# RWKV macaron block: phase 0's v stage placed ahead of phase 1's k stage

**Profile.** How to read it: one execution, slowest core, us unless ns; L and a number is a source line. 1 busy time by engine, 2 the same in 40 slices (tenths; PEclk the granted TensorE clock), 3 DMA queues, 4 the chain that set the end, 5 groups by cost and what they waited for, 6 DMA issues and landing times.

```text
span 1138.6 us, 18567 instructions; the slowest of 8 cores (1137.1 to 1138.6 us)
## 1 busy us (share of the span) xinstructions
PE 1120.8 (98%) x5318; PEld 517.9 (45%) x5318; DVE 882.7 (78%) x1422; ACT 723.5 (64%) x1105; POOL 359.7 (32%) x516
## 2 busy tenths in 40 slices
PE   6999999999999999999999999999999999999998
PEld 3554444444444444444444444444444444444443
DVE  6686999865867889986587788987756978999643
ACT  5647787874566468685556648787464655878821
POOL 5452664601011245650111017472001101737100
PEclk8999999999999999999999999999999999999999
DMA  9994520224421010113441102011434100102211
GB/s 184 176 162 75 75 38 11 39 83 123 149 44 38 1 32 7 38 24 112 107 148 38 20 1 38 1 38 38 157 89 125 30 10 1 38 1 38 57 56 74
DMA packets 106370, 71.51 MB, mean 63 GB/s; under 512 B 90784, under 2 KB 90784, under 8 KB 106272
## 3 DMA queue, kind: packets, MB, share of 16 engines
q1 hardware_dynamic: 97632, 53.55, 18.8%
q0 software_dynamic: 8640, 16.78, 9.1%
HBM read 46.19 MB, written 16.78 MB: 55 GB/s over the span
## 4 chain that ended last, share of the span: by engine, by line
PE 96%; DMA 1%; ACT 1%; DVE 1%; issue 1%; POOL 0%; SPq 0%; DVEq 0%; ACTq 0%; POOLq 0%
PE G L435 46%; PE G L448 19%; PE G L450 19%; PE G L617 4%; PE G L615 4%; PE G L466 2%; PE TD L617 1%; PE TD L615 1%; DMA R<-x 1%; PE G L582 0%; PE TD L417 0%; ACT X L1142 0%; DVE X L760 0%; POOL fwvt_s L1307 0%; ACT wot_s L1133 0%
## 5 line engine op out<-in xcount | busy, mean ns | idle before, releaser
L716 DVE SCALAR_TENSOR_TENSOR X<-zfm,small,X 128x512 bf16<-128x512 bf16 x432 | 312.8, 761 | 27.4 <-ACT X L1090 27.1
L1090 ACT ACTIVATE X<-zfm,cst_s 128x512 bf16<-128x512 bf16 x432 | 278.0, 709 | 0.2
L435 PE MATMUL G<-X,fwkt_s 128*128 128x512 bf16 x928 | 202.9, 379 | 0.0
L1322 POOL TENSOR_SCALAR small<-small 128x1 f32<-128x1 f32 x96 | 28.7, 299 | 495.3 <-DVE small L708 449.3
L450 PE MATMUL G<-fwrt_s,X 128*128 128x512 bf16 x480 | 181.9, 379 | 0.0
L448 PE MATMUL G<-fwrt_s,X 128*128 128x512 bf16 x480 | 181.9, 379 | 0.0
L448 PE MATMUL G<-fwvt_s,E 128*128 128x512 bf16 x472 | 178.9, 379 | 0.0
L450 PE MATMUL G<-fwvt_s,E 128*128 128x512 bf16 x472 | 178.9, 379 | 0.0
L1028 ACT ACTIVATE ztm<-R,small 128x1024 bf16<-128x1024 f32 x93 | 114.1, 1232 | 58.6 <-POOL small L1328 57.0
L738 DVE SCALAR_TENSOR_TENSOR E<-E,G 128x1024 f32<-128x1024 f32 x61 | 74.4, 1220 | 96.8 <-PE G L450 88.8
L435 PEld LDWEIGHTS G<-X,fwkt_s 128*128 128x128 bf16 x928 | 90.8, 98 | 109.1
(11 more groups left out here) (101 smaller groups left out, 1444.2 us busy)
## 6 DMA issues: line engine op xcount, KB each, us to landing
out<-R SPq DMA_DIRECT2D x31, 512.0 KB, 2.6
R<-x SPq DMA_DIRECT2D x28, 512.0 KB, 3.7
fwkt_s<-fwkt POOLq DMA_DIRECT2D x8, 256.0 KB, 8.6
R<-x POOLq DMA_DIRECT2D x4, 512.0 KB, 17.9
fwrt_s<-fwrt POOLq DMA_DIRECT2D x8, 256.0 KB, 14.2
fwvt_s<-fwvt POOLq DMA_DIRECT2D x8, 256.0 KB, 9.3
wkt_s<-wkt POOLq DMA_DIRECT2D x8, 256.0 KB, 13.6
wvt_s<-wvt POOLq DMA_DIRECT2D x8, 256.0 KB, 22.5
```

The lines of the kernel that those rows point to most:

```text
L435: last = t_.matmul(bank(f), w3[name][:, j, 128 * cc:128 * (cc + 1)], x[:, cc, :], start=cc == 0, stop=cc == 7)
L716: v.scalar_tensor_tensor(x, z3[seq_of(p)][:, cc, LEAD - 1:LEAD + BLK - 1], omu_ap(p, m, cc), x, ALU.mult, ALU.add).then_inc(vX, 1)
L1090: s_.activation(xslot(p, m)[:, cc, :], z3[seq_of(p)][:, cc, LEAD:LEAD + BLK], AF.Identity, scale=mu_ap(p, m, cc)).then_inc(aM, 1)
```

**Timings so far.**

| what | value |
|---|---|
| time, median of 3 runs | 1139.7 us (1139.67 to 1139.74) |
| the profiled execution: time / span of the slowest core | 1140.14 us / 1138.6 us |
| TensorE, matmuls | 1120.8 us, 98% of the span |
| VectorE | 882.7 us, 78% |
| ScalarE | 723.5 us, 64% |
| GpSimd | 359.7 us, 32% |
| ScalarE's tanh of a token tile (L1133), mean | 1016 ns |
| busy in 40 to 50 us: TensorE / VectorE / ScalarE | 9.17 / 2.94 / 7.01 us |
| busy in 50 to 60 us: TensorE / VectorE / ScalarE | 8.79 / 9.47 / 8.39 us |
| busy in 110 to 120 us: TensorE / VectorE / ScalarE | 10.00 / 9.53 / 9.92 us |
| busy in 120 to 130 us: TensorE / VectorE / ScalarE | 9.88 / 9.89 / 5.97 us |

**Reference program.**

```python
def ffn(x):                       # W_r, W_k, W_v; mu_r, mu_k
    x_prev = shift_by_one_token(x)
    xr = mu_r * x + (1 - mu_r) * x_prev
    xk = mu_k * x + (1 - mu_k) * x_prev
    r = sigmoid(xr @ W_r.T)
    k = xk @ W_k.T
    return r * (square(relu(k)) @ W_v.T)

def attn(x):                      # Wk, Wv, Wr, Wo, decay ew, first u
    xk, xv, xr = (x * m + x_prev * (1 - m) for m in (mix_k, mix_v, mix_r))
    k, v, r = xk @ Wk.T, xv @ Wv.T, sigmoid(xr @ Wr.T)
    # token by token, in each head, states sa and sb:
    #   out = (sa + exp(u+k) * v) / (sb + max(sum(exp(u+k)), 1e-6))
    #   sa = ew * sa + exp(k) * v ; sb = ew * sb + sum(exp(k))
    return (r * out) @ Wo.T

x = x + 0.5 * ffn(layernorm(x))
x = x + attn(layernorm(x))
x = x + 0.5 * ffn(layernorm(x))
```

**Patch.** Phase 0's v stage moves ahead of phase 1's k stage, and takes its first three token tiles in turns over the pieces of fwvt. fwvt is issued ahead of the last two tiles of the second sequence's rows, and all of its `rstd` behind it, ahead of the attention's weights. The transposes of phase 1 move from r of phase 0 and k of phase 1 to v of phase 0 and k of phase 1; those of phase 2 move by one tile. VectorE and ScalarE follow in their own orders, and tiles 2 and 3 of phase 1 (n of 6 and 7) are normalized and evicted by ScalarE.

```diff
...
 HALF = BLK // 2
-DVE_EVICTS = (0, 1, 2, 6, 7)
-DVE_NORMS = (3, 6, 7)
+DVE_EVICTS = (0, 1, 2)
+DVE_NORMS = (3,)
 LEAD = 16
...
 def k_fill(p):
-
-    return 16 * p if p < 2 else fill_no(p)
+    return fill_no(p)
 
...
     if p == 0:
-        return (8 if name[0] == "r" else 24) + 2 * t
-    return (32 if p == 1 else fill_no(p) + 8) + 2 * RV.index(name)
+        return (8 if name[0] == "r" else 16) + 2 * t
+    return fill_no(p) + 8 + 2 * RV.index(name)
 
...
         out = of_k(0)
-        for t in range(4):
-            out += of_tile(0, f"r{t}")
-        out += of_k(1)
-        for t in range(4):
-            out += of_tile(0, f"v{t}")
-        out += of_rest(1)
-        for p in range(2, NPH):
+        for name in sorted(RV):
+            out += of_tile(0, name)
+        for p in range(1, NPH):
             out += of_k(p) + of_rest(p)
...
                     pair(t, cc)
-                if cc == 4:
-                    transposes(1, 0)
             ready(6)
...
             pair(1, 6)
-            transposes(1, 1)
             ready(7)
...
                     half_chunk(1, j, cc, 0)
-                if cc == 1:
-                    transposes(1, 2)
-                elif cc == 3:
-                    transposes(1, 3)
             for j in range(4, 6):
+                transposes(1, j - 2)
                 for cc in range(8):
...
         def v_of_first():
+
+            def pair(t, cc):
+                f = v_banks(0, t)
+                if cc == 0:
+                    bank_free(f)
+                    bank_free(f + 1)
+                a = ka(0, cc)[:, 128 * t:128 * (t + 1)]
+                t_.matmul(bank(f), a, w3["fwvt"][:, cc, 0:512],
+                          start=cc == 0, stop=cc == 7)
+                mm = t_.matmul(bank(f + 1), a, w3["fwvt"][:, cc, 512:1024],
+                               start=cc == 0, stop=cc == 7)
+                if cc == 7:
+                    mm.then_inc(sV, 1)
+
             t_.wait_ge(vKa, 8)
-            for t in range(4):
-                c = slice(128 * t, 128 * (t + 1))
-                token_tile(0, t, v_banks(0, t), lambda cc: ka(0, cc)[:, c],
-                           "fwvt").then_inc(sV, 1)
+            for cc in range(3):
+                weight_ready(0, "fwvt", cc)
+                pair(0, cc)
+                pair(1, cc)
+                if cc == 1:
+                    transposes(1, 0)
+            for cc in range(3):
+                pair(2, cc)
+            transposes(1, 1)
+            for cc in range(3, 6):
+                weight_ready(0, "fwvt", cc)
+                for t in range(3):
+                    pair(t, cc)
+            weight_ready(0, "fwvt", 6)
+            weight_ready(0, "fwvt", 7)
+            for t in range(3):
+                pair(t, 6)
+                pair(t, 7)
+            for cc in range(8):
+                pair(3, cc)
 
...
                                "fwvt").then_inc(sV, 1)
-                    if p == 1 and t < 2:
-                        transposes(2, 2 * t)
-                        transposes(2, 2 * t + 1)
+                    if p == 1 and 0 < t < 3:
+                        transposes(2, 2 * t - 2)
+                        transposes(2, 2 * t - 1)
 
...
         r_of_first()
-        k_of_second()
         v_of_first()
+        k_of_second()
         ffn_rest(1)
...
                 mix(0, 1, cc)
-            for j in range(4):
+            for j in range(8):
                 square(0, j)
             stats(1, 0)
-            for j in range(4, 8):
-                square(0, j)
             stats(1, 1)
+            for cc in range(8):
+                half_mix(1, cc, 0)
+            gated_tile(0, 0)
             stats(1, 2)
-            half_mix(1, 0, 0)
+            gated_tile(0, 1)
+            gated_tile(0, 2)
             stats(1, 3)
-            half_mix(1, 1, 0)
-            norm(6)
-            half_mix(1, 2, 0)
-            norm(7)
-            half_mix(1, 3, 0)
-            evict_z(1, 2)
-            half_mix(1, 4, 0)
-            half_mix(1, 5, 0)
-            evict_z(1, 3)
-            for cc in range(6, 8):
-                half_mix(1, cc, 0)
+            gated_tile(0, 3)
+            residual(0, 0)
+            residual(0, 1)
             for cc in range(8):
                 half_mix(1, cc, 1)
-            for cc in range(4):
+            for cc in range(8):
                 mix(1, 1, cc)
...
                 square(1, j)
-                if j < 4:
-                    mix(1, 1, 4 + j)
-            for t in range(4):
-                gated_tile(0, t)
-                residual(0, t)
-                stats(2, t)
-            for t in range(4):
+                if j == 3:
+                    residual(0, 2)
+            residual(0, 3)
+            stats(2, 0)
+            stats(2, 1)
+            gated_tile(1, 0)
+            residual(1, 0)
+            stats(2, 2)
+            stats(2, 3)
+            gated_tile(1, 1)
+            residual(1, 1)
+            for t in range(2, 4):
                 gated_tile(1, t)
                 residual(1, t)
-                if t == 1 or t == 2:
-                    for cc in range(4 * t - 4, 4 * t):
-                        mix(2, 0, cc)
                 if t == 2:
+                    for cc in range(8):
+                        mix(2, 0, cc)
                     mix(2, 1, 0)
...
             column_before(1)
+            for t in range(3):
+                tanh_tile(0, t)
             norm(1, 0)
-            evict_z(1, 0)
+            tanh_tile(0, 3)
             norm(1, 1)
-            tanh_tile(0, 0)
+            evict_z(1, 0)
             evict_z(1, 1)
-            half_mu_z(1, 0, 0)
-            half_mu_z(1, 1, 0)
-            tanh_tile(0, 1)
-            tanh_tile(0, 2)
-            half_mu_z(1, 2, 0)
-            half_mu_z(1, 3, 0)
-            tanh_tile(0, 3)
-            for cc in range(4, 8):
+            for cc in range(8):
                 half_mu_z(1, cc, 0)
+            norm(1, 2)
+            evict_z(1, 2)
+            norm(1, 3)
+            evict_z(1, 3)
             column_kept(1)
...
                 half_mu_z(1, cc, 1)
-            for cc in range(4):
+            for cc in range(5):
                 mu_z(1, 1, cc)
...
                 relu(1, j)
-                if j < 4:
-                    mu_z(1, 1, 4 + j)
+                if j < 3:
+                    mu_z(1, 1, 5 + j)
+            tanh_tile(1, 0)
             norm(2, 0)
             norm(2, 1)
-            tanh_tile(1, 0)
             column_before(2)
+            tanh_tile(1, 1)
             evict_z(2, 0)
...
             norm(2, 3)
-            tanh_tile(1, 1)
+            tanh_tile(1, 2)
             evict_z(2, 2)
             evict_z(2, 3)
-            for cc in range(4):
-                mu_z(2, 0, cc)
-            tanh_tile(1, 2)
-            for cc in range(4, 8):
+            for cc in range(8):
                 mu_z(2, 0, cc)
...
         weight("fwkt", 6, 8)
-        loaded(0)
         weight("fwrt", 0, 5)
-        loaded(1)
+        loaded(0)
         weight("fwrt", 5, 8)
+        loaded(1)
+        weight("fwvt", 0, 8)
         loaded(2)
         loaded(3)
-        rstd(1, 0)
-        weight("fwvt", 0, 4)
-        rstd(1, 1)
-        weight("fwvt", 4, 6)
-        rstd(1, 2)
-        rstd(1, 3)
-        weight("fwvt", 6, 8)
+        for t in range(4):
+            rstd(1, t)
         weight("wkt", 0, 8)
```

More of the change, by code:

```diff
@@ L667, in tensor_program @@
         r_of_first()
+        v_of_first()
         k_of_second()
-        v_of_first()
         ffn_rest(1)
@@ L817, in first_two @@
                 square(1, j)
-                if j < 4:
-                    mix(1, 1, 4 + j)
-            for t in range(4):
-                gated_tile(0, t)
-                residual(0, t)
-                stats(2, t)
-            for t in range(4):
+                if j == 3:
[10 more added lines that the diff above has]
+            for t in range(2, 4):
                 gated_tile(1, t)
                 residual(1, t)
-                if t == 1 or t == 2:
-                    for cc in range(4 * t - 4, 4 * t):
+                if t == 2:
+                    for cc in range(8):
                         mix(2, 0, cc)
-                if t == 2:
                     mix(2, 1, 0)
@@ L1169, in first_two @@
             column_before(1)
+            for t in range(3):
+                tanh_tile(0, t)
             norm(1, 0)
+            tanh_tile(0, 3)
+            norm(1, 1)
             evict_z(1, 0)
-            norm(1, 1)
-            tanh_tile(0, 0)
             evict_z(1, 1)
-            half_mu_z(1, 0, 0)
-            half_mu_z(1, 1, 0)
-            tanh_tile(0, 1)
-            tanh_tile(0, 2)
-            half_mu_z(1, 2, 0)
-            half_mu_z(1, 3, 0)
-            tanh_tile(0, 3)
-            for cc in range(4, 8):
+            for cc in range(8):
                 half_mu_z(1, cc, 0)
+            norm(1, 2)
+            evict_z(1, 2)
+            norm(1, 3)
+            evict_z(1, 3)
             column_kept(1)
```

(14 more changed lines are left out.)

**Estimate beforehand.** The prediction took TensorE as the bound from 34 us on, so any wait added there lengthens the kernel. Its terms, -2.0 + 1.5 + 1.5 + 5.3 = 6.3 us, gave 1146.0 us, between 1141.5 and 1148.5 us.

**Outcome.** Change in run time: +0.91%.

The kernel with the change took 1150.6 us (median of 5 runs) against 1139.7 us before. The ratio is 1.0091, with a 95% interval of 1.0078 to 1.0105, so it is slower by 9 to 12 us.

A forecast was written before the change was run, and what follows sets the result against it.

The forecast's parts named there:

- The main cause: Phase 2's last two transposes move behind v tile 2 of phase 1: first exponential 5.9 us later against TensorE, 5.3 us waited.
- The waits in phase 2: Start of phase 2: TensorE waits for VectorE's mixes for r, which follow the later first exponential; 5.3 us.
- The sum: Whole kernel: -2.0 + 1.5 + 1.5 + 5.3 = 6.3 us more, or 1146.0 us.
- k of the second sequence: Before the second half of k1: its last two tiles are normalized only after several gated tiles; 1.5 us of waits return.
- The 2.0 us of waits in the kernel before: Prologue: 1.0 us for the mixed second sequence, 0.8 us for its first normalized tile, 0.2 us more; all saved.
- The waits at the end of k and in r and v of phase 1: With v0 no longer between k1 and r1, phase 1's mixes and squares are wanted as k1 ends; 1.5 us.
- The prediction's strongest rival: VectorE, done earlier with its mixes for v, absorbs the exponentials' lateness; only the prologue's saved waits count: 1138.5 us.
- the two returns of 1.5 us: Prologue: waits coming back before the second half of k1 and as k1 ends, 1.5 us each.

**Why the prediction was right in its direction and too small in its size.**

The prediction said 1146.0 us, at most 1148.5 us; the kernel took 1150.6 us.

- **The main cause, which the prediction named.** The transposes of phase 2's last two tiles were moved one token tile later. ScalarE's evictions, products and tanhs behind them form a nearly gapless chain to the first exponential (its longest gap is 0.42 us), VectorE's additions follow it one by one, and TensorE wants the last of them at once. With the later transposes, and the work that hangs on them, put alone into the kernel before, the time was 1147.7 us in place of 1139.8 us: 7.9 us of the whole change's 10.9 us between medians (10.4 us by the ratio). With the transposes of these two tiles alone put 3.45 us earlier in the kernel after, TensorE waited 2.4 us in place of 4.6 us and the time was 1146.4 us. The waits in phase 2 were forecast at 5.3 us and came to 4.6 us.
- **The step that failed: what the waits cost beyond themselves.** The sum put at nothing, without a reason, what TensorE's clock does behind such waits. After waits of 4.6 us within some 7 us TensorE was granted 1.2 GHz on seven of eight cores for its next matmuls. The nine matmuls behind the last wait took 1.96 us on the core that kept 2.4 GHz and 3.1 to 3.8 us on the others, and some lost up to 0.8 us more in the chunk behind, so 1.3 to 2.6 us a core. In the kernel before, the granted clock was 1.00 in all of this stretch. The Trainium skill, "TensorE: Matmul & The Clock Gate", Part 1, section "What's actually happening", says that a clock gate passes only some of the clock's pulses, and half of them in the throttled state. The 0.50 granted behind the waits agrees.
- **The step that was sized too small: k of the second sequence.** The return of waits there was put at 1.5 us and measured 3.5 us (1.71 us for the last normalized tile, 1.77 us for the first mix); these 2.0 us are the largest single part of what the sum lacked. The prediction named only the gated tiles that VectorE does first. ScalarE normalizes tile 3 only behind the eviction of tile 2, and that eviction waits for transposes that TensorE does 3.6 us into k. This order was in the diff and was read past. GpSimd's `rstd` for the same tile was late too. With the rows of these tiles loaded ahead of fwvt, and both tiles normalized in a row and transposed ahead of k, these waits were gone; TensorE then waited 1.6 to 3.2 us for fwvt, and the prologue, from the first r matmul to phase 2, was 3.0 us shorter as a mean of the cores. The timeline of GpSimd and of VectorE after the change shows the late `rstd`:

```profile
66.67 2.22 POOL L1342 TENSOR_SCALAR small<-small 128x1 f32<-128x1 f32 x1 [0.18 <-POOL small L1339]
```

```profile
66.49 2.35 DVE L768 SCALAR_TENSOR_TENSOR R<-E,R 128x1024 f32<-128x1024 f32 x2
```

  A step on 128 single numbers, which took 0.27 us for the tile before, took 2.22 us beside VectorE's two residual sums, and ended with them. The Trainium skill, "GPSIMD Engine Reference", section "Specifications", says that GpSimd shares its SBUF interfaces with VectorE, contending with instructions that read two SBUF inputs. These sums read E and R, both in SBUF, and the trace agrees. The tile's normalization began at 69.04 us, right behind the eviction that ended at that time, while `rstd` was done at 68.89 us, so by these rows hardly anything is won by mending one of the two alone:

```profile
68.03 1.01 ACT L1070 COPY zfm<-TD 128x1024 bf16<-128x1024 bf16 x1 [3.52 <-PE TD L412]
69.04 1.24 ACT L1045 ACTIVATE ztm<-R,small 128x1024 bf16<-128x1024 f32 x1
```

- **What held.** The 2.0 us of waits in the kernel before went away as foreseen. (The 0.8 us among them were a wait for the second normalized tile, at 44.84 us, and not for the first as the prediction read it; nothing rests on that.) The waits at the end of k and in r and v of phase 1 were put at 1.5 us and were 1.2 us (0.56 + 0.26 + 0.36). No wait for fwvt in phase 0's v stage was foreseen; the slowest core had none, three others waited 0.8 to 1.3 us.
- **The sum again, on the slowest cores.** The prologue cost 2.8 us net where 1.0 us was forecast; phase 2's start cost 7.0 us where 5.3 us was forecast: 4.6 us of waits, 0.4 us in k, 1.4 us at the lower clock on that core (3.36 us less 1.96 us) and some 0.6 us that are left over around the four breaks. With 0.5 us later on this is 10.3 us, and the spans differ by 10.2 us. The sum had 6.3 us. Of the 4.0 us between them, 2.0 us are the waits in k of the second sequence, 1.4 us the clock, 1.5 us the three small terms (0.4, 0.6 and 0.5 us), and the other waits were 1.0 us smaller than forecast; the last 0.1 us is rounding. Where the 0.4 us in k come from is open: its gaps are too short to be listed as waits, and it was 14.0 us long with the later transposes alone, 14.2 us with the whole change and 13.8 us before.
- **The other way out.** The prediction's strongest rival was that VectorE, having done its mixes for v sooner, absorbs the late exponentials, which was to give 1138.5 us. (That number doesn't follow from the prediction's own terms: 2.0 us of saved waits alone give 1137.7 us, and with the two returns of 1.5 us 1140.7 us.) It didn't happen. VectorE's timeline after the change:

```profile
119.55 1.41 DVE L735 SCALAR_TENSOR_TENSOR X<-zfm,small,X 128x512 bf16<-128x512 bf16 x2
123.03 1.43 DVE L735 SCALAR_TENSOR_TENSOR X<-zfm,small,X 128x512 bf16<-128x512 bf16 x2 [2.07 <-ACT E L1268]
...
135.38 0.71 DVE L735 SCALAR_TENSOR_TENSOR X<-zfm,small,X 128x512 bf16<-128x512 bf16 x1
```

  It stood idle for 2.07 us until the first exponential was done, and from there to the end of the last mix for r took 13.1 us (123.03 to 136.09 us), all of it busy. In the kernel before this work took as long, and ended just in time but for some 0.3 us: the row of 16 r matmuls at 126.10 us took 3.75 us to the start of the next row, where 3.45 us is full speed.

**What to carry to other kernels.**

When a step is moved later on the busiest engine, follow the whole chain that hangs on it over the stage's end, and compare its last link with the moment when the busy engine wants it: here 2 us of waits were taken out of the prologue, 4.7 us of others came in, and 7 us were lost in a phase that the title of the change does not mention. Read for each wait which instructions stand ahead of its releaser in that engine's own order. And price a cluster of short waits of TensorE above its sum, since the matmuls behind it can run at half the clock.

**What the hardware showed that was not expected.**

- The clock fell although no single wait was longer than 1.7 us: four waits of 1.15, 0.89, 0.89 and 1.68 us, with six matmuls or fewer between them, were followed by a granted clock of 0.50 on seven of eight cores. With the transposes of two tiles put earlier, two waits were left, 0.68 and 1.68 us, and four of eight cores kept 1.00. Cores whose waits agreed to 0.02 us differed in their clock; why is open. So the loss has to be given as a range, from 0 to 2.6 us a core with the whole change, and up to 2.8 us with the later transposes alone.
- A tiny GpSimd operation ended with the VectorE sums beside it that read both operands from SBUF: it took 2.22 us beside two of them, and at 92.40 us, where one such sum ran from 92.48 to 93.70 us, it took 1.35 us. Beside a VectorE product that reads one operand from a PSUM bank it took 0.27 us, as it does alone. Spans of GpSimd are rough in this profile.

```profile
62.85 0.27 POOL L1342 TENSOR_SCALAR small<-small 128x1 f32<-128x1 f32 x1 [0.18 <-POOL small L1339]
...
92.40 1.35 POOL L1342 TENSOR_SCALAR small<-small 128x1 f32<-128x1 f32 x1 [0.18 <-POOL small L1339]
```

```profile
62.67 1.21 DVE L757 SCALAR_TENSOR_TENSOR wot_s<-wot_s,G 128x1024 f32<-128x1024 f32 x1
...
92.48 1.22 DVE L765 SCALAR_TENSOR_TENSOR R<-E,R 128x1024 f32<-128x1024 f32 x1
```
